# Two chained cross-attention layers: key blocks copied in two tiles ahead of each batch, and a new order in the setup

## What was changed

- In the setup `vT0` is filled before `m` and `rb0`, and TensorE's wait on the load of `wqv0` moves with it. VectorE makes `cT_lo` after `rb0`, ahead of the first `vvs`.
- `query_bias` is done by ScalarE, right after `cT_hi`, where VectorE did it between the fourth and the fifth `vh`.
- The copy into `blk_k` is split into two halves. For batches 1 to 3 they are done by VectorE at the ends of tiles 4 and 5 of the batch before, and no longer first thing in the head. Each is written as a maximum over an axis of length one, where it was a copy.
- In a head `l0_out(b, 3)` comes ahead of `pT(b - 1, 7, 1)` on TensorE, and `rstd_of(b - 1, 7)` comes after `x1(b, 5)` instead of `x1(b, 4)` on GpSimd.

```diff
+BLK_K_TILES = [4, 5]
...
-        SETUP = ([("kT0", i, "act") for i in range(DC)] + [("m", i, "act") for i in range(DC)] + [("rb0", 0, "dve")]
-                 + [("vT0", i, "dve") for i in range(DC)] + [("vvs", b, "dve") for b in range(NB)]
+        SETUP = ([("kT0", i, "act") for i in range(DC)] + [("vT0", i, "dve") for i in range(DC)]
+                 + [("m", i, "act") for i in range(DC)] + [("rb0", 0, "dve")] + [("vvs", b, "dve") for b in range(NB)]
...
-                loads = {"kT0": (ld_ctx_wk0, 16), "m": (ld_wqv0, 16)}
+                loads = {"kT0": (ld_ctx_wk0, 16), "vT0": (ld_wqv0, 16)}
...
-                pe.wait_ge(blk_k_ready, b + 1)
+                pe.wait_ge(blk_k_ready, 2 * (b + 1))
...
                 l0_out(b, 2)
+                l0_out(b, 3)
                 if prev:
                     pT(b - 1, 7, 1)
                     pT(b - 1, 7, 2)
                     pv(b - 1, 7, 0)
-                l0_out(b, 3)
-                if prev:
                     pv(b - 1, 7, 1)
...
                             copy(cT_hi, cT_sb).then_inc(cT_hi_ready, 1)
+                            query_bias()
...
+            def query_bias():
+                bq_view = bq_blk[:, :].rearrange("p (g n) -> p g n", g=STRIPS)
+                for h in range(2):
+                    ins = copy(bq_view[h * DK:(h + 1) * DK, :, h:h + STRIP + 3:STRIP + 2],
+                                        cols_sb[h * DK:(h + 1) * DK, C_BQ1:C_BQ1 + PAIRS].rearrange("p (g i) -> p g i", g=STRIPS))
+                ins.then_inc(bq_ready, 1)
...
-                    if what == "vT0" and n == 0:
+                    if what == "vvs" and n == 0:
                         dve.wait_ge(cT_hi_ready, 1)
                         v.tensor_tensor(cT_lo, cT_sb, cT_hi, ALU.subtract).then_inc(cT_lo_ready, 1)
-                    if what == "vvs" and n == 0:
                         sums_of_biases()
-                    if what == "rb1":
-                        query_bias()
...
-            def blk_k_copy(b, prev):
-                if prev:
+            def blk_k_half(b, h):
+                if b:
                     dve.wait_ge(g_filled, 6 * b)
-                view = blk_k[:, :].rearrange("p (r n) -> p r n", r=PAIRS)
-                v.tensor_copy(view[0:DK, :, 0:KEYS], kh_all[0:DK, :, bass.ds(b * KEYS, KEYS)])
-                v.tensor_copy(view[DK:P, :, KEYS:PW], kh_all[DK:P, :, bass.ds(b * KEYS, KEYS)]).then_inc(blk_k_ready, 1)
+                rows = slice(h * DK, (h + 1) * DK)
+                view = blk_k[rows, :].rearrange("p (r n) -> p r n", r=PAIRS)[:, :, h * KEYS:(h + 1) * KEYS]
+                v.tensor_reduce(view, kh_all[rows, :, bass.ds(b * KEYS, KEYS)].unsqueeze(3), AX.X, ALU.max).then_inc(blk_k_ready, 1)
...
             def head(b, prev):
-                blk_k_copy(b, prev)
+                if not prev:
+                    blk_k_half(b, 0)
+                    blk_k_half(b, 1)
...
                     ln_stats(b, s - 2, not prev)
+                    if b < LAST and s in BLK_K_TILES:
+                        blk_k_half(b + 1, BLK_K_TILES.index(s))
...
-                    if i == 4 and prev:
+                    if i == 5 and prev:
                         rstd_of(b - 1, 7)
```

## The program it belongs to

```python
# x (4, 1024, 256), ctx (4, 77, 256), bias = fside (4, 16, 1024, 77)
q = x @ Wq.T + bq;  k = ctx @ Wk.T + bk;  v = ctx @ Wv.T + bv
out = softmax(q @ k^T) @ v
s = out @ W1.T + b1 + out @ W2.T + b2 + out @ W3.T + b3
x1 = gamma * (out * sigmoid(s)) + x
qh, kh, vh = heads(x1 @ wq + bq), heads(ctx @ wk + bk), heads(ctx @ wv + bv)   # 16 heads of 64
w = softmax(qh / 8 @ kh^T + bias + bias)
y = merge(w @ vh) @ wo + bo + x1
y = (y - mean(y)) * rsqrt(var(y) + 1e-6) * ln_g + ln_b
```

## The kernel as it stood

| | |
|---|---|
| median of 3 runs | 398.21 us |
| profiled execution: its time, its span | 398.71 us, 396.8 us |
| busy, share of the span: PE (TensorE) / DVE / ACT / POOL | 96% / 74% / 79% / 72% |
| chain that ended last: PE / DVE / ACT / POOL / issue | 81% / 7% / 5% / 3% / 3% |
| granted TensorE clock, first slices of 9.9 us, in tenths | 9 9 9 6 9 9 |
| `blk_k` copies in the chain at the head of batch 1: L950, L951 | 0.76 us, 0.91 us |
| two `rstd_of` pieces (L1249, L1251) in the chain there | 0.52 us, 0.19 us |
| starts of two neighbouring `vh` matmuls (L357, L358), late in the setup | 38.66 us, 38.80 us |

### Profiler output for the unedited kernel

How to read it: one execution, slowest core, us unless ns; L and a number is a source line. 1 busy time by engine, 2 the same in 40 slices (tenths; PEclk the granted TensorE clock), 3 DMA queues, 4 the chain that set the end, 5 groups by cost and what they waited for, 6 DMA issues and landing times.

```text
span 396.8 us, 8215 instructions
## 1 busy us (share of the span) xinstructions
PE 380.7 (96%) x2688; PEld 354.4 (89%) x2688; DVE 293.9 (74%) x650; ACT 311.7 (79%) x1370; POOL 286.3 (72%) x281
## 2 busy tenths in 40 slices
PE   8987999999999999999999999999999999999994
PEld 6785979999999989999999889999999889999993
DVE  0954778788687777786887687868887677788875
ACT  3581666999988748999898568998979569989991
POOL 8662168579965896689865796688965895779863
PEclk9996999999999999999999999999999999999998
DMA  8774781226450170118440160136440230322001
GB/s 275 311 266 162 281 279 60 64 67 142 124 205 34 28 287 15 65 65 193 148 150 15 53 263 14 65 119 165 130 156 2 86 122 13 116 90 79 16 26 41
DMA packets 23684, 47.55 MB, mean 120 GB/s; under 512 B 10252, under 2 KB 14989, under 8 KB 23514
## 3 DMA queue, kind: packets, MB, share of 16 engines
q1 hardware_dynamic: 23264, 46.71, 36.0%
q10 hardware_dynamic: 378, 0.32, 0.3%
HBM read 40.28 MB, written 6.74 MB: 118 GB/s over the span
## 4 chain that ended last, share of the span: by engine, by line
PE 81%; DVE 7%; ACT 5%; POOL 3%; issue 3%; POOLq 0%; DVEq 0%; ACTq 0%
PE bank L357 22%; PE bank L358 21%; PE bank L359 21%; PE bank L523 8%; ACT attn L729 2%; PE bank L435 1%; ACT fs L760 1%; PE bank L469 1%; POOL xrow L1244 1%; POOL fs L1230 1%; PE bank L423 1%; PE bank L364 1%; PE bank L414 1%; ACT g_hi L710 1%; ACT pt_hi L749 1%
## 5 line engine op out<-in xcount | busy, mean ns | idle before, releaser
L760 ACT ACTIVATE fs<-fs,negmax 128x77 f32<-128x77 f32 x496 | 172.3, 354 | 17.1 <-DVE negmax L1008 12.5
L1230 POOL TENSOR_TENSOR fs<-fs,rsum 128x616 f32<-128x616 f32 x62 | 75.5, 1217 | 53.1 <-DVE rsum L1019 53.1
L760 ACT ACTIVATION_READ_ACCUMULATOR fs<-fs,negmax 128x1 f32 x496 | 95.5, 193 | 0.0
L1224 POOL TENSOR_TENSOR fs<-fs,rb 128x1232 f32<-128x1232 f32 x32 | 90.9, 2847 | 0.0
L357 PE MATMUL bank<-vo_hi,pt_hi 128*128 128x256 f32 x310 | 89.6, 289 | 0.0
L358 PE MATMUL bank<-vo_lo,pt_hi 128*128 128x256 f32 x310 | 86.7, 280 | 0.0
L359 PE MATMUL bank<-vo_hi,pt_lo 128*128 128x256 f32 x310 | 86.7, 280 | 0.0
L1003 DVE SCALAR_TENSOR_TENSOR fs<-fs,bank 128x462 f32<-128x462 f32 (+1 forms) x96 | 55.4, 578 | 30.7 <-PE bank L359 28.5
L357 PE MATMUL bank<-g_hi,x1T_hi 128*128 128x462 f32 (+1 forms) x192 | 71.8, 374 | 0.0
L358 PE MATMUL bank<-g_lo,x1T_hi 128*128 128x462 f32 (+1 forms) x192 | 67.1, 349 | 0.0
L359 PE MATMUL bank<-g_hi,x1T_lo 128*128 128x462 f32 (+1 forms) x192 | 66.9, 348 | 0.0
(11 more groups left out here) (164 smaller groups left out, 752.9 us busy)
## 6 DMA issues: line engine op xcount, KB each, us to landing
fs<-in_fside SPq DMA_DIRECT2D x32, 616.0 KB, 4.0
xT_sb<-in_xT SPq DMA_DIRECT2D x4, 1024.0 KB, 6.2
out<-work SPq DMA_DIRECT2D x32, 128.0 KB, 1.7
rb<-rb_rows SPq DMA_DIRECT2D x4, 616.0 KB, 5.8
xrow<-in_x SPq DMA_DIRECT2D x4, 512.0 KB, 5.0
xrow<-in_x SPq DMA_DIRECT2D x4, 384.0 KB, 3.2
blk_v_hi<-vh_parts SPq DMA_DIRECT2D x8, 154.0 KB, 4.6
blk_v_lo<-vh_parts SPq DMA_DIRECT2D x8, 154.0 KB, 4.8
```

The lines of the kernel that those rows point to most:

```text
L760: ins = nc.scalar.activation(e, e, ACT.Exp, bias=negmax[:, s % 2, h:h + 1], accum_out=sums[:, s % 2, h:h + 1])
L1224: g_.tensor_tensor(f_slot(s), f_slot(s), rb1[:, :], ALU.add).then_inc(f_biased, 1)
L1230: g_.tensor_tensor(p, p, rsum[:, s % 2, h0:h1].unsqueeze(2).broadcast_to([P, h1 - h0, KEYS]), ALU.mult).then_inc(probs_ready, 1)
```

## A guess before measuring

TensorE was taken to bound the kernel, so only its idle or slow time could be won: 4.3 + 1.5 + 0.3 + 1.5 = 7.6 us, to 390.6 us, 8 times in 10 between 388.0 and 394.2 us.

## On the chip

The kernel now needs 2.6% less time.

The changed kernel takes 387.44 us (median of 4, 387.21 to 387.84) beside 398.07 us before: 0.9735 of it, 95% interval 0.9715 to 0.9756, or 10.6 us less. The forecast was 390.6 us, and its range began at 388.0 us.

What follows compares the result with a forecast made beforehand.

Steps and rivals of the forecast that it cites:

- The main cause: Setup, ahead of `rb1`: TensorE idles behind VectorE's late `query_bias` copies; doing them early on ScalarE saves 4.3 us.
- That sum: Setup: 4.3 us for the wait ahead of `rb1`, 1.5 us for the low clock, 0.3 us for the `vT0` order.
- The price of the low clock: Setup, after the idle stretch: granted clock 0.67 for 5 us with 25 matmuls, 3.5 us without the fall; 1.5 us less.
- The new order: Setup: filling `vT0` earlier may remove a few tenths ahead of `m` and `vvs`; counted as 0.3 us.
- the term of the heads: Three heads: only TensorE's waits on `pt_lo` and `x1`, 2.3 us in all, can be won; 1.5 us counted.
- The extra work in tiles 4 and 5: Tiles 4 and 5: VectorE, busy 7.94 of 10 us, absorbs the `blk_k` halves, some 0.9 us each.
- The feared other side: Setup and tiles: later loads swallow the setup's gain, and tile work holds up TensorE 0.8 us in six places: 400 us.

## Looking back

### Why the prediction was wrong

The direction and the places were right; the gain was under-sized, 7.6 us for 10.6.

**The main cause held.** The largest part is the setup: TensorE stood idle for 4.30 us ahead of `rb1`, waiting for two copies of 64x8 elements on VectorE, which were queued behind four `vh` splits and took 2.50 us themselves. With these copies on ScalarE alone the wait is gone, and the kernel took 394.0 us beside 398.39; with the new order of `vT0` too, 392.61 us beside 398.56. The forecast counted 6.1 us for the setup, and 5.95 us were measured.

**That sum came out by errors that cancel.** The price of the low clock was put at 1.5 us, counted on the `vh` matmuls only, and for these it is right: the four fills took 5.0 us for 3.5. But `rb1` itself ran at the granted clock of 0.50, the lower of the two levels (1.2 GHz), 2.28 us for 1.24, so that 1.04 us come on top. When TensorE was kept busy with 18 extra products during the same wait, the clock stayed at 1.00, `rb1` and the fills took 4.69 us for 7.24, and the kernel took 396.61 us beside 398.39. The Trainium skill, page "TensorE: Matmul & The Clock Gate", Part 1, names the same two levels for an idle and a busy TensorE; the windows agree with 0.50 behind the wait and 1.00 without it. The new order was put at 0.3 us and brings about 1.6 us by the medians: `vvs` starts at 12.50 us instead of 13.68, and the chain by `kh`, `wo_hi` and `wo_lo` to the store of `vh` moves with it. Against that, the forecast named the store and reload of `vh` only as a risk and set nothing for them in the sum. In the profiled run of the kernel with both setup edits TensorE waits 1.5 us for the gate behind the store and 1.0 us for the reload; in the changed kernel 0.9 us are lost there.

**The step that failed is the term of the heads.** The forecast held that only TensorE's listed waits on `pt_lo` and on `x1` (`xrow` in the list), 2.3 us in three heads, could be won, because "in 118 to 124 us TensorE is busy throughout"; of these it counted 1.5 us and gave no reason for leaving out a third. The heads' edits alone took the kernel from 398.39 to 394.67 us, 3.7 us. Three things were wrong. The window that was read ends at 124 us, and the first gap begins behind it. All the waits close, not two thirds of them. And the list is short of the true gaps. The kernel before, TensorE's timeline in the head of batch 1:

```profile
122.88 2.27 PE L435 MATMUL bank<-blk_k,wqT_sb 128*128 128x154 f32 x16
125.60 0.44 PE L523 MATMUL bank<-ident,fs 128*128 128x128 f32 x2 [0.45 <-DVE pt_lo L1029]
...
127.72 2.27 PE L435 MATMUL bank<-blk_k,wqT_sb 128*128 128x154 f32 x16
...
134.60 0.40 PE L359 MATMUL bank<-vvs_hi,aT_lo 128*128 128x512 f32 x1
135.11 0.88 PE L523 MATMUL bank<-ident,fs 128*128 128x128 f32 x6
...
143.71 0.38 PE L469 MATMUL bank<-ident,xrow 128*128 128x128 f32 x2
144.43 0.44 PE L469 MATMUL bank<-ident,xrow 128*128 128x128 f32 x2 [0.34 <-POOL xrow L1244]
```

Behind the second group of sixteen the next matmul starts after 2.10 us (127.72 to 129.82). Behind the first it could thus have started at 122.88 + 2.10 = 124.98 us; it started at 125.60, a gap of 0.62 us where the wait is put at 0.45. The last matmul of a group is recorded as busy for a while after the next could have started, and the wait is counted only from its end: the one of 134.60 us lasts to 135.00, while such matmuls start 0.23 us apart. By starts the three gaps are 0.62, 0.28 and 0.50 us, 1.40 us a head; the middle one has no wait at all beside it. The three heads gained 1.39, 1.40 and 1.35 us.

**Which edit did it.** Moving the `blk_k` copies out of the head alone closed the first gap and most of the second and took 396.35 us beside 398.39: layer 0's softmax starts sooner, and with it ScalarE's row of work, on which both waits hang. In the chain before, the two copies and the start of the softmax on VectorE are followed by these pieces, up to the input of the matmuls that start at 125.60 us:

```profile
122.88 1.48 ACT attn L729 x8
124.35 0.95 ACT pt_hi L749 x2
```

Moving `rstd_of` behind `x1(5)` alone closed the third and took 397.5 us beside 398.56.

**The extra work in tiles 4 and 5 cost nothing,** as forecast. From the transposes of one tile to those of the next, in the two stretches that hold the halves for batch 1, it takes 7.95 and 7.96 us before (94.74 to 102.69 to 110.65) and after (87.92 to 95.87 to 103.83). What the forecast did not look at is the first head, where the halves for batch 0 stay and take 1.60 us as maxima, for 0.96 us as copies: there the change loses 0.4 us, since the first product of `vvs` with layer 0's output starts 9.56 us behind `energy`, where it was 9.18 us.

**The feared other side did not come.** The forecast's way to 400 us was that the transfers behind the setup swallow its gain and that the work in the tiles holds up TensorE. Of this only a part of the first showed, as the 0.9 us lost behind the store of `vh`.

### What to carry to other kernels

A small instruction that sits late in one engine's queue can hold the engine that sets the time; look at what ends the longest wait of that engine, and whether the producer's inputs were ready long before. Price an idle stretch of TensorE with the slow matmuls behind it, all of them, and then ask which transfer becomes the next limit. A rewritten instruction that costs nothing where its engine has time to spare can cost where another engine waits for it, so price it in every place where it stands. Where TensorE looks busy throughout, measure its gaps from the starts of its matmuls, not from idle time.

### What the runs showed of the hardware that was not expected

The two `query_bias` copies took 2.50 us on VectorE and 0.41 us on ScalarE. On VectorE the first ran while GpSimd worked on `wo_lo` (27.87 to 32.38 us). It took 2.31 us, from 30.10 to 32.41 us, and so ended with GpSimd's instruction; the second, behind it, took 0.17 us (2310 and 172 ns in the view of the tile `bq_blk`). The sums of the biases show the same. VectorE and GpSimd before, in the timeline of 13 to 19 us:

```profile
13.37 4.85 POOL L1340 TENSOR_TENSOR g_lo<-fs,g_hi 128x1024 fp32r<-128x1024 f32 x2 [4.36 <-ACT g_hi L693]
13.49 2.52 DVE L925 TENSOR_TENSOR xT_sb<-xT_sb 77x256 f32<-77x256 f32 x1
```

And after:

```profile
13.80 0.41 DVE L930 TENSOR_TENSOR xT_sb<-xT_sb 77x256 f32<-77x256 f32 x1
14.14 4.92 POOL L1342 TENSOR_TENSOR g_lo<-fs,g_hi 128x1024 fp32r<-128x1024 f32 x2 [5.13 <-ACT g_hi L694]
```

The same sum of 77x256 takes 0.41 us ahead of GpSimd's subtraction and 2.5 us beside it. The first of the two `blk_k` copies took 0.46 us while GpSimd was idle and 0.84 us in the heads; written as a maximum over one element it takes 0.78 us in all eight places, also beside GpSimd (at 97.36 us, where GpSimd works from 97.10 to 97.83). The Trainium skill, page "SBUF — State Buffer", section "Who interferes with whom", says that a VectorE copy in a two-port mode, or an instruction with two SBUF inputs beside a GpSimd instruction that reads SBUF, blocks or is blocked for the whole of the other instruction, and that a reduction is not affected on trn2; these durations agree. That the `query_bias` copy ran in such a mode no row shows. How much of the 4.30 us wait this lengthening caused was not run by itself: an estimate from the second copy's 0.17 us is that without it both, which started at 30.10 us, would have ended some 2.1 us sooner.

The last part of the store of `vh` took 5.9 us from issue to landing before (issued at 44.35 us) and 9.0 us after (at 35.68 us), although it is the same size. Before, the transfers ahead of the store had ended: the DMA engines' share is 0.00 from 38 to 41 us. After, the first part is issued at 33.31 us, 2.5 us behind two loads of `fside` that take 6.3 us to land, and the share is 1.00 from 33 to 41 us. That these loads are the cause is likely, but no run tried it by itself.
